# The MLP norm of an attention stage: reciprocal roots by row, spread over the partitions by DMA

### What is the reference?

```python
x = x + o @ wo
h = shift_token(x)
mu = h.mean(-1, keepdims=True)
var = h.var(-1, keepdims=True)
h = (h - mu) / jnp.sqrt(var + 1e-05) * lg + lb
h = h @ w1 + b1
a, g = jnp.split(h, 2, axis=-1)
h = a * jax.nn.gelu(g, approximate=False)
x = x + h @ w2 + b2
```

### What was edited?

The mean of squares is formed by four products, one for each tile of the chunk. Each uses 32 columns of the averaging matrix and writes 32 partitions of 128 columns, so that tile `j` lies in partitions `32j` to `32j + 31`. The root is taken of these [128, 128] instead of [128, 512], and ScalarE does it behind the copies of the turned queries and keys of the same step. SyncE stores one row of each tile (2 KB in all) in device memory and loads it again into all partitions as `rstd` (256 KB). VectorE forms the normed product at the head of the next step.

```diff
+    roots_of_chunk = nc.dram_tensor("at_roots", (2, CH), F32, kind="Internal").ap()
@@ sync_program, behind the two v_mix transfers of step g
+            c = chunk_at(g, 3)
+            if c is not None:
+                sp.wait_ge(s["rooted"], up_to(c))
+                if c >= 1:
+                    sp.wait_ge(s["spread"], 16 * c)
+                sp.dma_start(roots_of_chunk[c % 2].rearrange("(j t) -> j t", t=TILE), root_rows[0:P:32]
+                             ).then_inc(s["rows_stored"], 16)
+                if c >= 1:
+                    sp.wait_ge(s["normed"], up_to(c - 1))
+                sp.wait_ge(s["rows_stored"], 16 * (c + 1))
+                sp.dma_start(rstd[:], roots_of_chunk[c % 2:c % 2 + 1].partition_broadcast(P)
+                             ).then_inc(s["spread"], 16)
@@ variance
-        nc.tensor.matmul(glu[VARIANCE_BANK][:], mean[:], power[:], start=True, stop=True
-                         ).then_inc(s["variance"], 1)
+        for j in range(PER_CHUNK):
+            last = nc.tensor.matmul(glu[VARIANCE_BANK][32 * j:32 * j + 32, 0:TILE], mean[:, 0:32],
+                                    power[:, j * TILE:(j + 1) * TILE], start=True, stop=True)
+        last.then_inc(s["variance"], 1)
@@ root
-        nc.scalar.activation(ln[:], glu[VARIANCE_BANK][:], ACT.Ln, bias=EPS_LN).then_inc(s["logged"], 1)
+        nc.scalar.activation(ln[:], glu[VARIANCE_BANK][:, 0:TILE], ACT.Ln, bias=EPS_LN).then_inc(s["logged"], 1)
         act.wait_ge(s["logged"], up_to(c))
         if c >= 1:
-            act.wait_ge(s["normed"], up_to(c - 1))
-        nc.scalar.activation(rstd[:], ln[:], ACT.Exp, scale=-0.5).then_inc(s["rooted"], 1)
+            act.wait_ge(s["rows_stored"], 16 * c)
+        nc.scalar.activation(root_rows[:], ln[:], ACT.Exp, scale=-0.5).then_inc(s["rooted"], 1)
@@ scalar_step
             last.then_inc(s["kT_copied"], 1)
+        if chunk_at(g, 3) is not None:
+            root(chunk_at(g, 3))
...
             nc.scalar.activation(power[:], glu[WO_BANK][:], ACT.Square).then_inc(s["squared"], 1)
-        if chunk_at(g, 3) is not None:
-            root(chunk_at(g, 3))
@@ vector_step
     def vector_step(g):
+        c = chunk_at(g, 4)
+        if c is not None:
+            dve.wait_ge(s["spread"], 16 * (c + 1))
+            if c >= 1:
+                dve.wait_ge(s["values"], up_to(c - 1, PARTS_OF_HID))
+            nc.vector.tensor_tensor(normed, glu[WO_BANK][:], rstd[:], ALU.mult).then_inc(s["normed"], 1)
...
             prods(chunk_at(g, 6), (2,))
-        c = chunk_at(g, 3)
-        if c is not None:
-            dve.wait_ge(s["rooted"], up_to(c))
-            if c >= 1:
-                dve.wait_ge(s["values"], up_to(c - 1, PARTS_OF_HID))
-            nc.vector.tensor_tensor(normed, glu[WO_BANK][:], rstd[:], ALU.mult).then_inc(s["normed"], 1)
```

More of the change, by code:

```diff
@@ L1781 @@
        "added scaled qT kT qT_copied kT_copied sim peak shifted prob total inv weighted pT pT_copied av oT_copied "
-       "wo attended centred squared variance logged rooted normed gates gelu values prod down branch summed "
+       "wo attended centred squared variance logged rooted rows_stored spread normed gates gelu values prod down branch summed "
        "masks hs hs2 mixed0 mixed1 stored")
@@ L1819, in attention @@
     power = sb("power", [P, CH])
-    ln = sb("ln", [P, CH])
+    ln = sb("ln", [P, TILE])
+    root_rows = sb("root_rows", [P, TILE])
     rstd = sb("rstd", [P, CH])
+    roots_of_chunk = nc.dram_tensor("at_roots", (2, CH), F32, kind="Internal").ap()
     two = ctx.enter_context(nc.psum_tensor("at_two", [P, 2, CH], F32))
```

### Where does the old version spend its time?

How to read it: one execution, slowest core, us unless ns; L and a number is a source line. 1 busy time by engine, 2 the same in 40 slices (tenths; PEclk the granted TensorE clock), 3 DMA queues, 4 the chain that set the end, 5 groups by cost and what they waited for, 6 DMA issues and landing times.

```text
span 1524.5 us, 23561 instructions
## 1 busy us (share of the span) xinstructions
PE 1341.7 (88%) x8112; PEld 728.5 (48%) x8128; DVE 1197.3 (79%) x1710; ACT 1004.0 (66%) x1676; POOL 923.5 (61%) x484
## 2 busy tenths in 40 slices
PE   6697899685789898988898889999999999999987
PEld 2255687231233333333333555555565556555553
DVE  2886453579999999999985888888888888878862
ACT  4464354676455555555544888888888888888863
POOL 0357344005999999999963666556556556556540
PEclk9876999896999999999998999999999999999999
DMA  3401222011334333354522111111112021211100
GB/s 113 123 11 41 70 61 86 25 29 58 95 105 113 101 97 102 113 167 129 165 57 45 29 43 36 42 29 36 35 29 47 17 50 36 50 35 36 39 19 28
DMA packets 68187, 96.88 MB, mean 64 GB/s; under 512 B 13754, under 2 KB 28516, under 8 KB 67812
## 3 DMA queue, kind: packets, MB, share of 16 engines
q1 hardware_dynamic: 64612, 90.11, 22.3%
q0 software_dynamic: 2304, 4.74, 0.9%
q10 hardware_dynamic: 1152, 0.53, 0.1%
HBM read 63.86 MB, written 8.41 MB: 47 GB/s over the span
## 4 chain that ended last, share of the span: by engine, by line
PE 46%; DVE 16%; ACT 10%; issue 6%; POOL 2%; DMA 0%; DVEq 0%; SPq 0%; ACTq 0%; POOLq 0%
DVE ssm_state L1681 8%; PE at_two L2002 7%; PE glu_bank L1938 5%; DVE ssm_seen L1690 5%; PE at_one L2098 5%; ACT home_dt L2207 4%; PE ssm_bank L1348 4%; PE glu_bank L1919 4%; PE at_two L1980 4%; PE at_two L2032 3%; PE at_one L2010 3%; PE glu_bank L1964 2%; PE ssm_bank L1382 2%; POOL ssm_dbu L1563 2%; DVE ssm_state L1611 1%
## 5 line engine op out<-in xcount | busy, mean ns | idle before, releaser
L2217 POOL TENSOR_TENSOR at_direct<-at_direct,home_u 128x1024 f32<-128x1024 f32 x64 | 151.2, 2363 | 275.7 <-DVE home_u L2308 275.7
L1563 POOL TENSOR_TENSOR ssm_dbu<-ssm_dtu,ssm_b_all 128x1024 f32<-128x1024 f32 x128 | 297.9, 2357 | 8.1 <-DVE ssm_state L1681 7.1
L1488 ACT ACTIVATE ssm_bank<-home_dt,ssm_decay 128x512 f32<-128x512 f32 x256 | 174.9, 690 | 155.8 <-DVE ssm_state L1681 154.1
L1348 PE MATMUL ssm_bank<-ssm_seen,ident 128*128 128x512 f32 x512 | 250.6, 614 | 30.4 <-DVE ssm_seen L1690 21.6
L1348 PEld LDWEIGHTS ssm_bank<-ssm_seen,ident 128*128 128x128 f32 x512 | 95.7, 194 | 152.0 <-issue 92.7
L1681 DVE TENSOR_TENSOR_SCAN ssm_state<-ssm_bank,ssm_carry,ssm_dbu 128x512 f32<-128x512 f32 x128 | 155.3, 1265 | 0.4 <-POOL ssm_dbu L1563 0.4
L1681 DVE TENSOR_TENSOR_SCAN ssm_state<-ssm_bank,ssm_dbu 128x512 f32<-128x512 f32 x128 | 147.5, 1206 | 4.2 <-POOL ssm_dbu L1563 2.9
L2002 PE MATMUL at_two<-home_u,at_hs 128*128 128x512 f32 x256 | 126.4, 617 | 7.6 <-ACT at_kT L2145 5.5
L2222 POOL TENSOR_TENSOR home_z<-home_z,at_inv 128x1024 f32<-128x1024 f32 x64 | 121.5, 1899 | 18.6 <-DVE at_inv L2319 18.6
L2345 DVE TENSOR_REDUCE at_peak<-at_scores 128x8 f32<-128x1024 f32 x64 | 78.2, 1222 | 62.2 <-PE at_scores L2065 51.0
L2228 POOL TENSOR_TENSOR at_direct<-at_direct,at_rnorm 128x1024 f32<-128x1024 f32 x64 | 121.9, 1905 | 0.2
(11 more groups left out here) (266 smaller groups left out, 3069.7 us busy)
## 6 DMA issues: line engine op xcount, KB each, us to landing
ssm_b_all<-ssm_b_rows SPq DMA_DIRECT2D x128, 256.0 KB, 3.3
at_v_mix<-at_v SPq DMA_DIRECT2D x112, 128.0 KB, 2.4
ssm_c_all<-ssm_b_rows SPq DMA_DIRECT2D x40, 256.0 KB, 3.6
at_hs<-branch SPq DMA_DIRECT2D x64, 128.0 KB, 2.3
moe_w<-in_moe_w SPq DMA_DIRECT2D x16, 256.0 KB, 6.1
home_z<-moe_to_experts SPq DMA_DIRECT2D x36, 64.5 KB, 1.8
x<-in_x SPq DMA_DIRECT2D x8, 256.0 KB, 3.5
branch<-moe_from_experts SPq DMA_DIRECT2D x8, 256.0 KB, 4.8
```

The costliest lines, as they stand in the source:

```text
L1348: last = nc.tensor.matmul(bank[Y0 + half][:], ident[:], seen[:, n % 2, half], start=n == 0, stop=n == STATES - 1)
L1488: nc.scalar.activation(bank[DA0 + half][:], chunk_of(dt[:, half], t), ACT.Exp, scale=decay[:, half, n:n + 1]).then_inc(r[f"da{half}"], 1)
L1563: nc.gpsimd.tensor_tensor(dbu[:, i % RING], dtu[:, t % 2], b_all[:, i % B_RING:i % B_RING + 1, :].broadcast_to([P, 2, CH]), ALU.mult).then ...
L2217: nc.gpsimd.tensor_tensor(direct[:, n % TURNED], direct[:, n % TURNED], crossed[n % 2], ALU.add).then_inc(s["added"], 1)
```

### How long did it take before?

| | before |
|---|---|
| time, median of 3 | 1525.76 us |
| the profiled execution: time, span | 1526.34 us, 1524.5 us |
| busy share of the span: PE, DVE, ACT, POOL | 88%, 79%, 66%, 61% |
| the 16 products L2338, one each: median, first and last start | 692 ns, 916.4 us, 1510.0 us |
| mean of squares L1933: 32 records (two per product), median | 592 ns |
| logarithm L2106 and exponential L2110, 16 each: median | 600 ns, 631 ns |

### What was expected?

In the attention-only last 600 us the chain of waits was taken to run mostly on TensorE. Late spread 24.5, the end 7.5 and step 3 itself 2.5 us sum to 34.5 us more: 1560 us, range 1544 to 1572.

### Did it help?

The edit cost 3.3% of the run time.

The changed kernel takes 1577.08 us (median of 4, 1573.96 to 1579.04), the kernel before beside it 1526.97 us: a ratio of 1.0327, 95% interval 1.0311 to 1.0344. It is slower by 50.1 us; the profiled spans differ by 52.7 us (1577.2 against 1524.5).

A forecast was written before the change was run, and what follows sets the result against it.

The forecast's parts named there:

- the late spread: In chunks 0, 2, ..., 12 the store waits behind the mixes, so gates start 3.5 us later each, 24.5 us together.
- The step that failed: Gate products in the seven chunks 0, 2, ..., 12: only their later start was counted, 3.5 us each, no longer run time.
- The odd chunks: Where a step opens a sequence or has no tile, the spread lands near 1250.2, in time for a product near 1252.
- the even chunks' own 0.2 us: Step 3 itself was to lose about 0.2 us in each of 13 chunks, the even ones among them.
- the end: Last chunks, no work to hide behind: 4.6 us for the last, about 2.5 for chunk 14, 0.5 for chunk 13; 7.5 us.
- what the step gave back: After the late gates in the seven chunks, nothing later in the step was to give back the 3.5 us.
- The early root: Root ahead of the exponential on ScalarE in step 3; that step was to lose about 0.2 us in 13 chunks, 2.5 us.
- The rival by which the time would have come out at 1516 us: Spread lands before the next step in all chunks, ScalarE's saved 0.6 us counts in each of 16; chance of faster 0.04.

### Why was the prediction wrong?

The change was forecast to cost 34.5 us (1560 us, 1544 to 1572); it cost 50.1 us. The direction was right, and so was the mechanism of its largest term, the late spread; two terms of the sum were not: the clock of the gates behind the wait, and the place of the product in the odd chunks.

The main cause of the measured loss is the place of the store in SyncE's queue. In chunks 0, 2, ..., 12 it stands behind the two value mixes, which wait for the value copy, so that roots ready at 1002.23 us are stored at 1007.11 us and spread by 1012.27 us. With the store and the spread put ahead of the mixes and nothing else altered the kernel took 1546.94 us, 30.1 us less than the 1577.08 us of the changed kernel. That takes in the lower clock that the wait left behind.

- **The late spread in seven chunks, 3.5 us each.** The prediction had the spread land after the mixes and the gates start that much later. This is right in mechanism and size. The gates of chunk 2 start 6.69 us behind the reciprocal of the step before (1013.04 less 1006.35), 3.12 us in the kernel before (1002.04 less 998.92): 3.57 us later. Over the seven chunks it is 24.6 us, 24.5 forecast. A part of this is luck: the prediction's own times (1255.4 against 1251.6 to 1251.8) give 3.6 to 3.8 us, and the store took 1.70 to 1.76 us to land in these chunks, not 2.3.
- **The step that failed: that a late start was all that the seven chunks lose.** The gates were counted as equally long before and after. After 2.80 to 3.88 us of idle time TensorE began them at a granted clock of 0.50 and took 4.40 to 5.49 us; over the seven chunks they add up to 33.5 us instead of 19.2, which is 14.3 us that the sum did not have. Late start and slow gates make 38.9 us, of which 38.0 reach the end of the two steps. The 14.3 us are the largest miss, and alone nearly the 15.6 us by which the time was off. With three unused products filling that wait the kernel took 1563.44 us, 13.6 us less, though VectorE still waited 20.9 us for the spread instead of 22.6.
- **The odd chunks, "in time for a product near 1252".** This failed too. The spread was in time, the product was not. It had been put at the head of VectorE's step, but that head is reached only after the subtraction of the peak from the step before, when TensorE has done its transposes; it idled 0.94 us, and the gates took 2.84 us. Forecast were 0.2 us a chunk, measured 1.14 us: 5.7 us more in the six odd chunks. Smaller misses the other way (the even chunks' own 0.2 us, the end, what the step gave back) hide this in the total. With the product moved alone, in the kernel before, a chunk lost 0.94 to 1.01 us and the kernel took 1534.44 us. Once the spread comes early this is what remains of the loss in chunks 1 to 12, and the gates start 1.2 to 1.3 us later than in the kernel before; the end costs 6.1 us even then.
- **The early root, 0.2 us.** Not shown apart. With the store early a chunk loses 1.14 to 1.16 us, with the product moved alone about 1.0 us; the rest of the change, the early root with it, can have cost at most the 0.15 us between them. ScalarE's shorter root (0.28 + 0.31 us instead of 0.60 + 0.63) bought no time that a run shows.
- **The end, 7.5 us for chunks 13 to 15.** The forecast was 4.6, 2.5 and 0.5 us for chunks 15, 14 and 13. Measured were 6.3 us (7.8 less 1.5), otherwise shared out. From root to gates the last chunk went from 0.77 us to 5.79 us, 5.0 us more (4.6 forecast), and its gates then started at a granted clock of 0.50; from the start of the gates to the end of the span it took 16.3 us instead of 13.8. Chunk 14, put at 2.5 us, lost about 1 us (from the last reciprocal to the logarithm of chunk 15 it is 24.3 us instead of 23.4).

The rival by which the time would have come out at 1516 us needed the spread ahead of the next step in all chunks and ScalarE's saving on the chain. With the store ahead of the mixes the first was so in 14 of 16 chunks: 1546.94 us, no gain.

### What carries over to other kernels?

Before a transfer goes between two steps of a pipeline, find what stands ahead of it in its queue: the queue keeps program order, and here a store of 2 KB waited 4.9 us for a copy that it had nothing to do with. When a wait moves onto TensorE, count the wait and then the work behind it at the clock that it will find; here the second was over half of the first (14.3 us of slower gates behind 24.6 us of late start). And an operation "at the head of the next step" starts only when its engine has left the old one: compare that time with the time at which its reader arrives.

### What did the runs show of the hardware?

The granted clock fell in each of the seven even chunks after TensorE had idled 2.80 to 3.88 us (0.50 in the windows from 1013.0 and from 1102.3 us), and never after the 1.04 us or less that it idled ahead of the gates elsewhere in chunks 0 to 12, whatever the kernel. The kernel before shows it as well, behind chunk 13: 3.51 us idle, then 5.37 us for eight records that took 3.67 us at a granted clock of 1.00, with the product moved alone. Between these idle times their length alone did not decide it: at chunk 13 the engine idled 2.63 us both in the changed kernel and with the store put first, and the gates behind it took 4.54 us in the one and 2.84 us in the other. Nor did it set how long the clock stayed down: 4.54 us of gates after 3.88 us of idle time, 5.49 us after 3.11. Products whose result nobody reads held the clock at 1.00.

A store of four rows of 512 bytes to device memory landed in 1.58 to 1.76 us, and the load that spreads them over 128 partitions in 3.0 to 3.6 us, over the three kernels that have them. The Trainium skill ("DMA: Bandwidth & Descriptors", section "Rules for kernel authors") advises to issue a DMA early and to wait on it late; by that rule, the trace agrees, with 30.1 us between the two orders of the queue.

Four products of 32 weight columns took the place of one of 128 in the mean of squares (272 to 297 ns a record, overlapping, instead of 592 ns). TensorE was busy with it for 6.8 us instead of 16.5 in all; no run shows that this shortened the kernel.
